# Two PSUM banks for turned tiles, a third read-out buffer, an earlier front end, and first factors made eight tiles at a time

### What does this kernel compute?

```python
x = _layernorm(x + L0(x, h0, a, temp, adj))      # attention: softmax(where(adj>0, leaky_relu(f1+f2.T), -9e15)), two products with U
x = _layernorm(x + L1(x, adj, weight, bias))     # GCN: d * (adj + I) * d @ (x @ weight) + bias
x = _layernorm(x + L2(x, adj, ...))              # GCN + layer norm + Mamba, below
x = _layernorm(x + L3(x, adj, W, B))             # weights(adj) @ (x @ W + B)
...
h = relu(adj @ x @ gcn_w + gcn_b); h = layernorm(h) * ln_g + ln_b
xz = h @ w_in; xc, z = xz[:, :256], xz[:, 256:]
u = silu(causal_conv4(xc) + conv_b)
dbc = u @ w_xp
dt = softplus(dbc[:, :8] @ w_dt + b_dt); B = dbc[:, 8:24]; C = dbc[:, 24:]
dA = exp(dt[:, :, None] * A); dBu = dt[:, :, None] * B[:, None, :] * u[:, :, None]
hst = dA_t * hst + dBu_t; ys_t = hst @ C_t        # a scan over the 4096 nodes, 256 x 16 states
y = (ys + u * D_skip) * silu(z); return y @ w_out
```

### Which lines change?

- Mamba: `hC` gets a third buffer, and `ta`, `xn` and `xTt` are put into one room of SBUF so that it fits. The front end of the next chunk moves: the first half of the convolution from behind step 8 to step 6, the second from 10 to 9, the first Silu from 11 to 10, the store of B and C from 23 to 20, the copy of the time step from 30 to 31. The natural logarithm of both halves becomes one instruction. `EARLY` falls from 8 to 6, so the root of the norm and what follows it are hooks of the later steps.
- Stage d: turned tiles alternate between two PSUM banks, and the count of off-range entries (`check`) moves from the middle of the norm to the head of the step.
- Start of stage a: 64 ScalarE and 64 VectorE instructions on 128x128 tiles become 8 on each engine with 128x1024, with 8 products on GpSimd ahead of them; the low halves of `y1` come ahead of the second mask, and one group of comparisons behind the low halves.

```diff
@@ -146,7 +146,11 @@
         red = sb("red", [P, 4], F32)
-        ta = sb("ta", [P, 2, 2 * COLS], F32)
+
+        room = sb("room", [P, 4 * COLS + 2 * D + 2 * P], F32)
+        ta = room[:, 0:4 * COLS].rearrange("p (k n) -> p k n", k=2)
+        xn = room[:, 4 * COLS:4 * COLS + 2 * D].rearrange("p (k d) -> p k d", k=2)
+        xTt = room[:, 4 * COLS + 2 * D:].rearrange("p (k d) -> p k d", k=2)
...
@@ -160,9 +164,7 @@
         rstd = sb("rstd", [P, 2], F32)
-        xTt = sb("xTt", [P, 2, P], F32)
         state = sb("state", [P, NH * DS], F32)
-        xn = sb("xn", [P, 2, D], F32)
...
@@ -178,6 +180,9 @@
+
+        raws = [feat, y1b[:, :, :].rearrange("p t d -> p (t d)").bitcast(F32).rearrange("p (t d) -> p t d", d=D)]
+        eights = [slice(t, t + 8) for t in range(0, NT, 8)]
...
@@ -247,7 +252,7 @@
         dBu = s2T[:, :, :].rearrange("p a n -> p (a n)").bitcast(F32).rearrange("p (k t) -> p k t", t=T)
-        hC = [m[:, a, :].bitcast(F32) for m in (mT,) for a in range(2)]
+        hC = [mT[:, 0, :].bitcast(F32), mT[:, 1, :].bitcast(F32), room[:, 0:T]]
...
@@ -261,17 +266,17 @@
-        PE_AHEAD = {8: range(8), 10: range(8, 16), 12: range(16, 18), 14: range(18, 20), 16: range(20, 22), 18: [22], 20: [23], 26: [24], 27: [25], 29: [26], 30: [27]}
-        ACT_AHEAD = {11: [0], 13: [1], 15: [2], 17: [3], 19: [4], 21: [5], 23: [6], 24: [7, 8], 25: [9, 10], 26: [11, 12], 30: [13]}
+        PE_AHEAD = {6: range(8), 9: range(8, 16), 12: range(16, 18), 14: range(18, 20), 16: range(20, 22), 18: [22], 20: [23], 26: [24, 25], 29: [26], 30: [27]}
+        ACT_AHEAD = {10: [0], 13: [1], 15: [2], 17: [3], 19: [4], 21: [5], 23: [6], 24: [7, 8], 25: [9, 10], 26: [11], 27: [12], 31: [13]}
         DVE_AHEAD = {30: [0]}
-        SYNC_AHEAD = 23
+        SYNC_AHEAD = 20
...
         SYNC_D = {21: [0], 28: [1]}
-        EARLY = 8
+        EARLY = 6
...
@@ -494,7 +499,7 @@
                     if h == 0:
-                        ch.begin(a, 4 * NH)
+                        ch.begin(a, 3 * NH + 1)
...
@@ -515,16 +520,17 @@
                         ch(s.activation(w, ex[:, h, :], ACT.Identity, bias=1.0))
+                    elif h == 0:
+                        s.wait_ge(S["m_dt"], c * NH + NH)
+                        s.wait_ge(S["m_bcS"], c * 16 + (CR["m_bcS"] + 16))
+                        passed(s)
+                        ch(s.activation(lnw, halves(dtu4, a), ACT.Ln))
                     else:
-                        if h == 0:
-                            s.wait_ge(S["m_dt"], c * NH + NH)
-                            s.wait_ge(S["m_bcS"], c * 16 + (CR["m_bcS"] + 16))
-                        passed(s)
-                        ch(s.activation(lnw[:, h, :], w, ACT.Ln))
-                        passed(s)
-                        s.activation(w, w, ACT.Identity, bias=1.0, scale=-1.0).then_inc(S["m_sp"], 1)
-                        if h == NH - 1:
-                            ch.end()
+                        for h in range(NH):
+                            w = half(dtu4, a, h)
+                            passed(s)
+                            s.activation(w, w, ACT.Identity, bias=1.0, scale=-1.0).then_inc(S["m_sp"], 1)
+                        ch.end()
...
@@ -566,10 +572,10 @@
             def behind(c, a):
-                return {8: lambda: scaled(c, a, 0, TPC // 2), 9: lambda: scaled(c, a, TPC // 2, TPC), 10: lambda: store(c, a)}
+                return {7: lambda: root(c), 8: lambda: scaled(c, a, 0, TPC // 2), 9: lambda: scaled(c, a, TPC // 2, TPC), 11: lambda: store(c, a)}
...
                 if more:
-                    early({1: lambda: ahead(14, c + 1, a + 1), 7: lambda: root(c)})
+                    early({1: lambda: ahead(14, c + 1, a + 1)})
...
@@ -643,8 +649,9 @@
                 v.wait_ge(S[f"m_C{i % NB}"], c * (16 * PER // NB) + 16 * (i // NB + 1))
-                v.wait_ge(S["m_y"], c * PER + (i + 1))
-                v.tensor_tensor(hC[i % NHC], hh[:, i % 4, :], BC[:, i % NB, 1, :], ALU.mult).then_inc(S["m_hC"], 1)
+
+                v.wait_ge(S["m_y"], c * PER + (i + (2 if i in (0, 1) else 1)))
+                v.tensor_tensor(hC[n % NHC], hh[:, i % 4, :], BC[:, i % NB, 1, :], ALU.mult).then_inc(S["m_hC"], 1)
...
@@ -662,6 +669,18 @@
                         hooks[i]()
+            def roots(c, a):
+
+                ct.begin(a, 3)
+                ct.k = 2
+                v.wait_ge(S["m_std"], c + 1)
+                ct(v.reciprocal(rstd8[:], rstd8[:]))
+                for t in range(TPC):
+                    ins = v.tensor_scalar(nb8[:, t:t + 1], mv8[:, t, 0:1], rstd8[:, t:t + 1], -1.0, ALU.mult, ALU.mult)
+                ins.then_inc(S["m_r"], 1)
+                ct.end()
+            def behind(c, a):
+                return {6: lambda: roots(c, a)}
...
@@ -676,15 +695,8 @@
                     ins.then_inc(S["m_var"], 1)
-                def roots():
-                    v.wait_ge(S["m_std"], c + 1)
-                    ct(v.reciprocal(rstd8[:], rstd8[:]))
-                    for t in range(TPC):
-                        ins = v.tensor_scalar(nb8[:, t:t + 1], mv8[:, t, 0:1], rstd8[:, t:t + 1], -1.0, ALU.mult, ALU.mult)
-                    ins.then_inc(S["m_r"], 1)
-                    ct.end()
                 if more:
-                    early({1: lambda: (gated(c, a, NH - 1), ahead(1, c + 1, a + 1)), 5: norms, 6: roots})
+                    early({1: lambda: (gated(c, a, NH - 1), ahead(1, c + 1, a + 1)), 5: norms})
...
@@ -1177,7 +1189,7 @@
                         if static == 1:
-                            p.wait_ge(S["s_y0"], 8 * g + 8)
+                            p.wait_ge(S["s_y0"], g + 1)
...
@@ -1192,7 +1204,7 @@
                         if static == 1 and j % 8 == 0:
-                            p.wait_ge(S["s_y0"], NT + j + 8)
+                            p.wait_ge(S["s_y0"], len(eights) + j // 8 + 1)
...
@@ -1200,7 +1212,7 @@
                 if static is None or 2 <= static < NT + 2:
-                    turn("b", it - 2, par)
+                    turn("b", it - 2, par, it - 2)
...
@@ -1231,12 +1243,12 @@
                 return products
-            def turn(st, t, par):
+            def turn(st, t, par, before):
                 p.wait_ge(S[st + "_x1" if st == "b" else st + "_x"], t + 1)
-                if st != "c":
-                    p.wait_ge(S[st + "_xTe"], t)
-                bank = 2 if st == "d" else 4
+                if before is not None:
+                    p.wait_ge(S[st + "_xTe"], before)
+                bank = 2 + par if st == "d" else 4
...
@@ -1254,7 +1266,7 @@
                     if static is None or static >= 2:
-                        turn(st, it - 2, par % 2)
+                        turn(st, it - 2, par % 2, it - 3 if st == "d" and (static is None or static >= 4) else None)
...
@@ -1286,6 +1298,11 @@
+
+            g.wait_ge(S["s_y0a"], 1)
+            for k in range(2):
+                for r in eights:
+                    g.tensor_tensor(raws[k][:, r, :], xs[:, r, :], Es[:, k, r].unsqueeze(2).broadcast_to([P, 8, D]), ALU.mult).then_inc(S["s_raw"], 1)
...
@@ -1359,10 +1376,10 @@
-                s.wait_ge(S["s_y0a"], 1)
                 for k, y in ((0, y1), (1, y2)):
-                    for t in range(NT):
-                        s.activation(y[:, t, 0:D], xs[:, t, :], ACT.Copy, scale=Es[:, k, t:t + 1]).then_inc(S["s_init"], 1)
+                    for n, r in enumerate(eights):
+                        s.wait_ge(S["s_raw"], k * len(eights) + n + 1)
+                        s.activation(y[:, r, 0:D], raws[k][:, r, :], ACT.Copy).then_inc(S["s_init"], 1)
...
@@ -1440,7 +1457,7 @@
                     s.wait_ge(S["d_xTp"], t + 1)
-                    s.activation(h2T[:, bass.ds(t * P + 3, P)], PS[:, 2, 0:P], ACT.Identity, scale=lng[:, 0:1], bias=lnb[:, 0:1]).then_inc(S["d_xTe"], 1)
+                    s.activation(h2T[:, bass.ds(t * P + 3, P)], PS[:, 2 + par, 0:P], ACT.Identity, scale=lng[:, 0:1], bias=lnb[:, 0:1]).then_inc(S["d_xTe"], 1)
...
@@ -1533,12 +1550,11 @@
-            def firstlow():
-
-                for k, y in ((0, y1), (1, y2)):
-                    for t in range(NT):
-                        v.wait_ge(S["s_init"], k * NT + t + 1)
-                        v.scalar_tensor_tensor(out=y[:, t, COLS:COLS + D], in0=xs[:, t, :], scalar=Es[:, k, t:t + 1], in1=y[:, t, 0:D], op0=ALU.mult, op1=ALU.subtract).then_inc(S["s_y0"], 1)
+            def firstlow(k, y):
+
+                for n, r in enumerate(eights):
+                    v.wait_ge(S["s_init"], k * len(eights) + n + 1)
+                    v.tensor_tensor(y[:, r, COLS:COLS + D], raws[k][:, r, :], y[:, r, 0:D], ALU.subtract).then_inc(S["s_y0"], 1)
...
@@ -1551,7 +1567,7 @@
                         low(it - o)
-                if static is None or static < NT - 4:
+                def over_next():
...
@@ -1561,6 +1577,8 @@
                     compare(1 - g, q)
+                if static is None or 0 < static < NT - 4:
+                    over_next()
...
@@ -1570,10 +1588,13 @@
```

(16 more changed lines are left out.)

### Where does the old version spend its time?

The page is one execution under the profiler, slowest core; times in us unless marked ns, Lnnn a source line. Parts: engine busy times, 40 slices in busy tenths (PEclk is TensorE's granted clock), DMA queues, the critical chain, the costliest instruction groups (busy, mean ns, idle before and its releaser), DMA issues. The chain is left out here.

```text
span 1493.0 us, 27639 instructions
## 1 busy us (share of the span) xinstructions
PE 1249.5 (84%) x8473; PEld 878.1 (59%) x8473; DVE 1217.4 (82%) x2351; ACT 608.2 (41%) x967; POOL 503.1 (34%) x273
## 2 busy tenths in 40 slices
PE   6399989998899999899989866688779787978554
PEld 3288878887788888788866655433233233323122
DVE  6989979986888888677764547789898999989996
ACT  6545545553011111222222362447545634663432
POOL 0000000000932222122100001377766857676882
PEclk9699999999899999999989988799999999999998
DMA  7389989995688888587765446487767867777882
GB/s 260 106 312 355 351 298 347 351 349 210 246 283 295 294 292 293 201 268 256 245 225 180 156 158 225 150 272 270 251 226 254 301 212 260 254 256 258 264 305 83
DMA packets 99964, 379.58 MB, mean 254 GB/s; under 512 B 11948, under 2 KB 25014, under 8 KB 91702
## 3 DMA queue, kind: packets, MB, share of 16 engines
q1 hardware_dynamic: 95720, 376.72, 73.2%
q10 hardware_dynamic: 4176, 2.10, 0.5%
HBM read 342.56 MB, written 36.21 MB: 254 GB/s over the span
## 5 line engine op out<-in xcount | busy, mean ns | idle before, releaser
L611 POOL TENSOR_TENSOR s2T<-feat,adjt 128x1024 f32<-128x1024 f32 x128 | 382.5, 2989 | 333.3 <-DVE feat L634 174.8
L444 PE MATMUL PS<-mT,idf 128*128 128x512 f32 x510 | 255.0, 630 | 107.5 <-DVE mT L647 107.5
L654 DVE TENSOR_TENSOR_SCAN y<-PS,state,s2T 128x1024 f32<-128x1024 f32 x128 | 300.0, 2344 | 24.7 <-ACT PS L536 24.7
L444 PEld LDWEIGHTS PS<-mT,idf 128*128 128x128 f32 x510 | 92.8, 195 | 259.7 <-DVE mT L647 173.3
L536 ACT ACTIVATE PS<-y2b,Aneg 128x1024 f32<-128x1024 f32 (+1 forms) x128 | 141.8, 1116 | 155.1 <-DVE y L654 153.7
L647 DVE TENSOR_TENSOR mT<-y,adjt 128x1024 f32<-128x1024 f32 x127 | 166.9, 1314 | 11.7 <-PE PS L444 11.7
L1673 DVE SCALAR_TENSOR_TENSOR adjt<-adjt 128x1024 f32<-128x1024 f32 (+1 forms) x96 | 157.6, 1642 | 16.6 <-DVE xn L1684 7.5
L1187 PE MATMUL PS<-y,s1T 128*128 128x262 f16 x1024 | 136.2, 281 | 30.5 <-DVE y L1541 23.0
L1399 ACT ACTIVATE rstd<-mv,sc 128x1 f32<-128x1 f32 x96 | 28.3, 295 | 310.7 <-DVE mv L1679 310.7
L1384 ACT ACTIVATE mT<-PS 128x1024 fp8e4<-128x1024 bf16 x128 | 124.3, 1024 | 24.5 <-PE PS L1173 24.2
L1264 PE MATMUL PS<-y,s1T 128*128 128x256 f16 x1024 | 129.2, 290 | 0.0
(11 more groups left out here) (238 smaller groups left out, 1676.0 us busy)
## 6 DMA issues: line engine op xcount, KB each, us to landing
adjt<-scratch_bc SPq DMA_DIRECT2D x256, 512.0 KB, 4.7
adjt<-in_adj_dram SPq DMA_DIRECT2D x32, 2048.0 KB, 10.5
adjt<-in_adj_dram SPq DMA_DIRECT2D x32, 1024.0 KB, 5.1
mT<-scratch_mT SPq DMA_DIRECT2D x64, 512.0 KB, 4.5
adjt<-in_adj_dram SPq DMA_DIRECT2D x64, 512.0 KB, 4.7
scratch_mT<-mT SPq DMA_DIRECT2D x32, 512.0 KB, 10.7
scratch_s1T<-s1T SPq DMA_DIRECT2D x32, 512.0 KB, 9.1
s1T<-scratch_s1T SPq DMA_DIRECT2D x32, 512.0 KB, 3.6
```

The costliest lines, as they stand in the source:

```text
L444: ins = p.matmul(PS[:, sums_at(h) + b, :], idf[:], hC[i % NHC][:, b * BANK:(b + 1) * BANK], start=False, stop=(n == DS - 1))
L611: g.tensor_tensor(dBu[:, i % 2, :], half(dtu4, a, h), BC[:, i % NB, 0, :], ALU.mult).then_inc(S["m_dBu"], 1)
L654: v.tensor_tensor_scan(hh[:, i % 4, :], decay(i), dBu[:, i % 2, :], state[:, i:i + 1], ALU.mult, ALU.add).then_inc(S["m_h"], 1)
```

### How long did it take before?

| what | before |
|---|---|
| median of 3 runs | 1504.27 us (1502.78 to 1505.53) |
| profiled execution, its own time | 1494.77 us |
| span of its trace | 1493.0 us |
| PE / DVE / ACT / POOL busy | 84% / 82% / 41% / 34% |
| mean granted TensorE clock, share of full | 0.948 |

### What did the forecast say?

VectorE's work was taken to bound the Mamba chunks, leaving about 12 us each to win. Mamba 27, start 6 and stage d 6 us sum to 39, taken as 36 because waits partly return: 1468 us, range 1450 to 1490.

### Faster or slower?

The edit saved 3.3% of the run time.

The changed kernel takes 1453.43 us (median, 1452.16 to 1456.43) against 1504.3 us before: ratio 0.9665, 95% interval 0.9647 to 0.9684, 50.9 us less.

What follows compares the result with a forecast made beforehand.

Steps and rivals of the forecast that it cites:

- Nine us a turn from the Mamba part, 27 in all: Mamba chunk turns: 4 us back at the first Silu, about as much at the second, one or two at the softplus; three turns.
- the two Silus: Mamba turn: starting the convolution two steps and Silu one step earlier regains 4 us, about as much at the second Silu.
- the softplus: Mamba turn, front end of the next chunk: one or two us a turn expected back there.
- The third buffer keeps TensorE's burst from holding VectorE: Mamba: with the convolution started earlier, a third buffer keeps the longer TensorE burst from holding VectorE; no separate size given.
- VectorE's work caps the gain at 12 us a chunk: Mamba: a chunk takes about 135 us with VectorE busy 123, so about 12 us a chunk can be won at most.
- Six us from stage d: Stage d: the second bank removes a few 3.84 us stalls on ScalarE's copy, the moved check shortens the norm; some 6 us.
- Six us won at the start: Start of stage a: eight wide low halves take about 10 us instead of 16.9, first matmuls come sooner; 6 us won.
- The prediction's way to a slower time: Waits only move to TensorE, chunks win nothing, and GpSimd's 20 us delay the first products 6 to 8 us: about 1510 us.

### Why was the prediction right, and which of its terms were not?

The forecast was 1468 us, 36 us less than before; measured were 1453.43 us, 50.9 less (ratio 0.9665, 0.9647 to 0.9684). Its range of 1450 to 1490 held.

**Main cause.** The Mamba part became 31.0 us shorter (first to last scan 513.75 to 482.75 us), because pieces of the next chunk's front end hold up the engines that feed the scan for less time. With the store of B and C put back to its old place alone 16.2 of these us were lost again, with the convolution and its first Silu put back alone 14.4. ScalarE makes the decay of every step and works in order; when one of its pieces waits for a convolution or a store, the decays behind it wait too, and VectorE's scan with them: behind a wait of 5.67 us for the convolution the scans stood 7.45 us apart, where the pitch is 3.44. The Trainium skill says in "PSUM — Partial Sum Buffer", section "Engine vs sequencer instructions", that the queues of ScalarE, VectorE and GpSimd are strict FIFO, first in, first out. The trace agrees: in those 5.67 us no decay ran. All of the gain lies in the three chunks that carry such pieces (11.3, 10.1 and 9.6 us); the last chunk took 117.4 us before and 117.5 after.

- *Nine us a turn from the Mamba part, 27 in all:* right in sum (10.1 us in the second chunk, 31.0 in all), wrong in how it is made up. The prediction gave some 8 us to the two Silus, the activations behind the two halves of the convolution, and one or two to the softplus, which holds the logarithm. In the second chunk the holes at the Silus went from 7.45 and 6.79 us only to 4.86 and 5.08, 4.3 us together. At the first, the convolution two steps earlier and its Silu one could take one step, 3.4 us, off ScalarE's wait of 5.67, not all of it; 2.6 came off. The hole at the softplus went from 9.25 to 3.44 us, 5.8 us, mostly because ScalarE's logarithm no longer waited for the store of B and C. The term that failed is the softplus, priced without measuring its hole. Two runs confirm both parts: with only the convolution and the first Silu back at their old steps Mamba took 14.4 us more (kernel 1469.9 us); with only the store of B and C back behind step 23, 16.2 us more (kernel 1472.4 us). The two make 30.6, near the whole gain.
- *The third buffer keeps TensorE's burst from holding VectorE:* right, and larger than thought. With two buffers and the new places Mamba took 22.4 us more, the scans stood 6 to 7 us apart behind each burst, and the kernel took 1477.6 us. But with three buffers and the convolution at its old steps the holes at the Silus were as long as before (8.1 and 6.8 us). So neither does it alone: the places bring the time and the buffer lets them have it. The losses of these three runs make 53 us against a gain of 31, so they may not be added.
- *VectorE's work caps the gain at 12 us a chunk:* right. The second chunk of 125.7 us has VectorE busy for 121.
- *Six us from stage d:* the mechanism was right, the size too small: 16.4 us (190.1 to 173.7). The prediction took one stall of 3.84 us for "a few such"; TensorE's wait for ScalarE's copy was 26.6 us in sum and went to none, of which 13.9 us came back as waits for VectorE's norm. With one bank alone put back the stage took 10.6 us more (kernel 1465.6 us). The mean granted clock of the stage rose from 0.88 to 0.93 and TensorE was busy 6.3 us less, but that is worth little here: with the old start of stage a put back alone, which keeps the two banks, the stage had a clock of 0.90 and TensorE busy as long as before, and it took 175.2 us; TensorE waited 25.2 us for the norm instead of 28.9. With the count moved back alone the stage took 176.1 us, 1 to 2 more than it took in runs that left it alone; how the two changes share the remaining 4 or so was not tried.
- *Six us won at the start:* wrong in sign. Eight wide low halves do take 9.3 us instead of 16.9, but GpSimd's products were taken to run beside VectorE's comparisons for nothing, and 24 of these took 19.3 us instead of 9.6. The first product of stage a came 7.0 us later and its last 2.6 us later. With the old start put back alone the comparisons took 9.6 us again, stage a ended 4.3 us earlier than in the changed kernel and the kernel took 1449.96 us, 3.5 less, though the intervals overlap. The prediction's way to a slower time had GpSimd hold up the first products by 6 to 8 us. The size is right, but GpSimd had ended at 48.3 us, long before VectorE began the low halves at 61.6 us; the delay came through VectorE's comparisons. GpSimd's eight products took 15.8 us, where 20 were reckoned from a mean of 2.46 us over four others.

That the sum came so near is in part luck: stage d gave 10 us more than was forecast, and the start lost where 6 us were to be won.

Of the 50.9 us the two traces show 42.7. The profiled execution of before was faster than its median by 9.5 us, and where those lie stays open.

### What carries over to other kernels?

When work for a later stage is put between the steps of a loop, measure the gap at each of its pieces, from scan to scan or its like, before pricing any: the largest hole here belonged to a store that an activation had to wait for, and putting its issue back by three steps cost 16 us. An earlier place for a burst, a piece that holds one engine for several microseconds, may need a buffer that lets the other engines run on during it: here the buffer with the old places left the holes at the Silus as they were, and the new places with two buffers left holes of 6 to 7 us behind each burst. Work moved to an idle engine can slow a busy one, as GpSimd's products slowed VectorE's comparisons from 9.6 to 19.3 us, so look at what the busy one does in those microseconds. A gain of a few us is read from its own stage: kernels with the same code up to stage d began it up to 5.5 us apart.

### What did the runs show of the hardware?

GpSimd's products on tiles in SBUF held VectorE one instruction for one. The stretch in which GpSimd ran its eight meets nine of VectorE (third bracket 9, fifth 8), the first of which just ends there; the other eight are two small products and six of the 24 comparisons. Each of the six took 2.0 to 2.1 us, a GpSimd product's length, and the other 18 took their usual 0.48 us:

```profile
32.50:48.30 15.80, 0.00 (x0) 0.00 (x0) 15.70 (x9) 8.11 (x8) 15.78 (x8) 0.50 0.11 46
```

The Trainium skill says in "SBUF — State Buffer", section "Who interferes with whom", that the two share one pair of ports, which a GpSimd instruction and a VectorE instruction of certain forms take for its whole length, one blocking the other. This trace agrees for the comparisons, and for a small product with two inputs in SBUF, which took 1.90 us there and 0.19 us before. The scans of the Mamba part, whose decay comes from PSUM, kept their 2.34 us while GpSimd was busy 96.5 of 125.7 us beside them.
